# An expert loop with sixteen tile buffers instead of eight, and the closing additions shared by VectorE and GpSimd

**Profiler page.** One profiled execution on the slowest core, in us unless ns is written; L12 is line 12 of the kernel. 1 busy time (PEld: TensorE's weight loads), 2 busy tenths in 40 slices (PEclk: granted clock), 3 DMA queues, 4 the chain that ended last, 5 costly groups with the idle time before them and its releaser, 6 DMA issues.

```text
span 1108.2 us, 14538 instructions
## 1 busy us (share of the span) xinstructions
PE 720.6 (65%) x5050; PEld 413.9 (37%) x5050; DVE 582.8 (53%) x1010; ACT 477.4 (43%) x960; POOL 309.0 (28%) x378
## 2 busy tenths in 40 slices
PE   6977999999999999999874003533533543443540
PEld 4533443444434444443474003433433433433440
DVE  6896888888888888885277102211121121121125
ACT  5805776777767777777572002111111111111120
POOL 5921223232322222221047760121121111111130
PEclk9966999999999999998976556666666666666665
DMA  5775111111111111100001211000000000000006
GB/s 181 251 265 202 32 32 32 32 32 32 32 27 34 30 29 35 34 6 2 1 4 49 73 51 29 19 22 26 20 21 27 19 20 28 20 19 29 21 28 227
DMA packets 43003, 57.49 MB, mean 52 GB/s; under 512 B 7458, under 2 KB 30372, under 8 KB 42532
## 3 DMA queue, kind: packets, MB, share of 16 engines
q1 hardware_dynamic: 36544, 44.67, 13.8%
q0 software_dynamic: 4352, 8.99, 2.2%
q10 hardware_dynamic: 2036, 2.90, 0.7%
HBM read 31.83 MB, written 25.25 MB: 52 GB/s over the span
## 4 chain that ended last, share of the span: by engine, by line
PE 50%; DVE 14%; DMA 14%; ACT 8%; issue 8%; POOL 5%; SPq 1%; ACTq 0%; POOLq 0%; DVEq 0%
PE ps L1168 12%; PE ps L1190 11%; DMA y_rows<-y_sb,hs 7%; DVE neg L836 6%; PE ps L1132 6%; DMA hs<-slots 5%; ACT probs L639 4%; POOL slots L542 4%; PE ps L1328 3%; PE ps L1326 3%; PE ps L1327 3%; PE ps L1316 2%; PE ps L1349 2%; PE ps L1338 1%; DVE g_f L1020 1%
## 5 line engine op out<-in xcount | busy, mean ns | idle before, releaser
L836 DVE TENSOR_REDUCE neg<-ps 128x2 f32<-128x1024 f32 (+3 forms) x320 | 344.5, 1115 | 57.1 <-PE ps L1132 37.2
L639 ACT ACTIVATE probs<-ps 128x512 f32<-128x512 f32 (+2 forms) x640 | 321.5, 555 | 120.6 <-PE ps L1190 112.9
L1316 PE MATMUL ps<-identf,hs 128*128 128x128 f32 x72 | 23.5, 429 | 281.3 <-issue 195.2
L481 POOL TENSOR_SCALAR_AFFINE_SELECT probs<-probs 128x512 f32<-128x512 f32 x128 | 81.2, 634 | 363.2 <-ACT probs L639 363.2
L1168 PE MATMUL ps<-probs,v_unit 128*32 128x512 f32 (+3 forms) x1536 | 169.5, 515 | 0.2 <-POOL probs L481 0.2
L1190 PE MATMUL ps<-q,k 64*128 64x512 f32 (+3 forms) x768 | 156.9, 432 | 18.7 <-ACT probs L639 13.4
L549 POOL DMA_INDIRECT y_rows<-y_sb,hs x72 | 68.9, 957 | 347.3 <-DVE y_sb L1033 336.0
L1010 DVE TENSOR_TENSOR h_lo<-ps,h_hi 128x256 fp32r<-128x256 f32 x36 | 15.3, 425 | 284.2 <-ACT h_hi L720 284.2
L720 ACT ACTIVATE h_hi<-ps 128x256 fp32r<-128x256 f32 x36 | 13.8, 383 | 296.8 <-PE ps L1316 296.8
L1132 PE MATMUL ps<-k,q 64*128 64x512 f32 (+2 forms) x640 | 129.1, 435 | 11.3 <-DVE neg L836 7.4
L1190 PEld LDWEIGHTS ps<-q,k 64*128 64x128 f32 x768 | 70.5, 190 | 149.9 <-ACT probs L639 130.5
(11 more groups left out here) (159 smaller groups left out, 923.3 us busy)
## 6 DMA issues: line engine op xcount, KB each, us to landing
q<-q_split SPq DMA_DIRECT2D x64, 104.0 KB
k<-k_split SPq DMA_DIRECT2D x64, 96.0 KB
hs<-slots SPq DMA_DIRECT2D x72, 65.0 KB, 1.8
q_split<-qk_hi SPq DMA_DIRECT2D x16, 256.0 KB, 4.1
k_split<-qk_hi SPq DMA_DIRECT2D x16, 256.0 KB, 4.2
y_tok<-y_rows SPq DMA_DIRECT2D x8, 512.0 KB, 7.3
x_sb<-in_x SPq DMA_DIRECT2D x4, 512.0 KB, 4.3
q_split<-qk_lo SPq DMA_DIRECT2D x8, 256.0 KB, 4.1
```

Source lines behind the costliest of these rows:

```text
L481: nc.gpsimd.affine_select(out=tile, in_=tile, compare_op=ALU.is_ge, fill=0.0, base=0, pattern=[[0, G], [1, P]], channel_multiplier=-1).the ...
L639: nc.scalar.activation(probs[:, q % BUFS, heads[0]:heads[-1] + 1, off:], ps[:, at % SCORE_RING, 0:len(heads) * (CH - off)].rearrange("p (h ...
L836: nc.vector.tensor_reduce(dst, src, axis=X, op=ALU.max, negate=True).then_inc(S["emptied"], 1)
```

**Timings so far.**

| what | value |
|---|---|
| median of 3 runs | 1105.38 us (1103.45 to 1108.96) |
| the profiled execution | 1109.98 us, its span 1108.2 us |
| busy share of the span: PE, DVE, ACT, POOL | 65%, 53%, 43%, 28% |
| TensorE's busy share in the slices of the expert loop | 0.3 to 0.5 |
| granted clock, as a share of full speed: first 600 us, expert loop | 0.9, 0.6 |
| one GpSimd addition of 128 x 512 floats (line 519) | 1.28 us |
| one VectorE addition of the same size (line 1050) | 0.69 us |

**Reference program.**

```python
def _L0_ffn_ref(hidden_states, wg, w1, w3, w2):
    x = hidden_states.reshape(-1, H)
    router_logits = x @ wg.T
    probs = jax.nn.softmax(router_logits, axis=-1)
    topk_w, topk_idx = jax.lax.top_k(probs, TOP_K)                # 2 of 8
    topk_w = topk_w / jnp.sum(topk_w, axis=-1, keepdims=True)
    expert_w = jnp.sum(jax.nn.one_hot(topk_idx, E, dtype=x.dtype) * topk_w[..., None], axis=1)
    h1 = jnp.einsum('th,eih->tei', x, w1)
    h3 = jnp.einsum('th,eih->tei', x, w3)
    y = jnp.einsum('tei,ehi->teh', jax.nn.silu(h1) * h3, w2)
    out = jnp.einsum('te,teh->th', expert_w, y)
...
x = x + ga * attention(modulated layernorm of x)
h = _layernorm(x, axis=-1) * (1 + cb) + sb
x = x + gb * _L0_ffn_ref(h, wg, w1, w3, w2)
```

**Modification.**

`TB` goes from 8 to 16, so a load waits for the scatter of tile t-16. The larger `hs` and `y_sb` move to the other shared region of SBUF (in place of `y_tok`, which takes their old one), and the last waits on the scatters allow for 72 not being a multiple of 16. In the closing part VectorE keeps the even chunks and GpSimd takes the odd ones, each with one of the two buffers of `o_sb`.

```diff
-TB = 8
+TB = 16
...
-                    [("hs", [P, TB, ROW], F32), ("y_sb", [P, TB, D], F32),
-                     ("h_hi", [P, 2, 2, P], F32R), ("h_lo", [P, 2, 2, P], F32R), ("s_f", [P, 2, 2, I], F32),
+                    [("h_hi", [P, 2, 2, P], F32R), ("h_lo", [P, 2, 2, P], F32R), ("s_f", [P, 2, 2, I], F32),
...
-                     ("o_sb", [P, 2, CB, D], F32)])
+                    [("y_tok", [P, NCH, CB, TOP, D], F32), ("o_sb", [P, 2, CB, D], F32)])
...
         r2 = region([("probs", [P, BUFS, G, CH], F32), ("v_unit", [P, BUFS, NB, G, 32], F32)],
                     [("pay", [P, B, TOP, NB, ROW], F32)],
-                    [("y_tok", [P, NCH, CB, TOP, D], F32)],
+                    [("hs", [P, TB, ROW], F32), ("y_sb", [P, TB, D], F32)],
...
             for k in range(TB):
-                sp.wait_ge(y_sent[k], 16 * (TILES // TB))
+                sp.wait_ge(y_sent[k], 16 * ((TILES - 1 - k) // TB + 1))
...
+            pool.wait_ge(S["gb_kept"], 1)
+            for n, i in enumerate(range(1, NCH, 2)):
+                rows = y_tok[:, i, :, 0, :]
+                pool.wait_ge(y_loaded[i], 16)
+                nc.gpsimd.tensor_tensor(rows, rows, y_tok[:, i, :, 1, :], ALU.add).then_inc(S["sum_odd"], 1)
+                pool.wait_ge(S["sum_odd"], n + 1)
+                nc.gpsimd.tensor_tensor(rows, rows, gb_rows[:, i // 2].unsqueeze(1).broadcast_to([P, CB, D]), ALU.mult
+                                        ).then_inc(S["scaled_odd"], 1)
+                pool.wait_ge(S["scaled_odd"], n + 1)
+                if n:
+                    pool.wait_ge(out_written[1], 16 * n)
+                nc.gpsimd.tensor_tensor(o_sb[:, 1], rows, x_sb[:, CB * i:CB * (i + 1), :], ALU.add
+                                        ).then_inc(S["o_odd"], 1)
...
             dve.wait_ge(S["gb_kept"], 1)
-            for i in range(NCH):
+            for n, i in enumerate(range(0, NCH, 2)):
                 rows = y_tok[:, i, :, 0, :]
                 dve.wait_ge(y_loaded[i], 16)
...
-                if i >= 2:
-                    dve.wait_ge(out_written[i % 2], 16 * (i // 2))
-                nc.vector.tensor_tensor(o_sb[:, i % 2], rows, x_sb[:, CB * i:CB * (i + 1), :], ALU.add
-                                        ).then_inc(S[("o_even", "o_odd")[i % 2]], 1)
+                if n:
+                    dve.wait_ge(out_written[0], 16 * n)
+                nc.vector.tensor_tensor(o_sb[:, 0], rows, x_sb[:, CB * i:CB * (i + 1), :], ALU.add
+                                        ).then_inc(S["o_even"], 1)
```

More of the change, by code:

```diff
@@ L213, in build @@
                      for t in ((f"q{k}", [P, L], F32R), (f"k{k}", [P, 2, L], F32R))],
-                    [("hs", [P, TB, ROW], F32), ("y_sb", [P, TB, D], F32),
-                     ("h_hi", [P, 2, 2, P], F32R), ("h_lo", [P, 2, 2, P], F32R), ("s_f", [P, 2, 2, I], F32),
+                    [("h_hi", [P, 2, 2, P], F32R), ("h_lo", [P, 2, 2, P], F32R), ("s_f", [P, 2, 2, I], F32),
                      ("g_f", [P, 2, 2, I], F32), ("gt_hi", [P, 2, CH], F32R), ("gt_lo", [P, 2, CH], F32R),
-                     ("full_tiles", [1, E, B * NB], F32), ("passed", [1, TILES, E], F32), ("left_out", [1, TILES, E], F32),
-                     ("o_sb", [P, 2, CB, D], F32)])
+                     ("full_tiles", [1, E, B * NB], F32), ("passed", [1, TILES, E], F32), ("left_out", [1, TILES, E], F32)],
+                    [("y_tok", [P, NCH, CB, TOP, D], F32), ("o_sb", [P, 2, CB, D], F32)])
         q_s = [r1[f"q{k}"] for k in range(BUFS)]
-        hs, y_sb, h_hi, h_lo, s_f, g_f, gt_hi, gt_lo = (
-            r1[n] for n in ("hs", "y_sb", "h_hi", "h_lo", "s_f", "g_f", "gt_hi", "gt_lo"))
-        full_tiles, passed, left_out, o_sb = (r1[n] for n in ("full_tiles", "passed", "left_out", "o_sb"))
+        h_hi, h_lo, s_f, g_f, gt_hi, gt_lo = (
+            r1[n] for n in ("h_hi", "h_lo", "s_f", "g_f", "gt_hi", "gt_lo"))
+        full_tiles, passed, left_out, y_tok, o_sb = (r1[n] for n in ("full_tiles", "passed", "left_out", "y_tok", "o_sb"))
         r2 = region([("probs", [P, BUFS, G, CH], F32), ("v_unit", [P, BUFS, NB, G, 32], F32)],
                     [("pay", [P, B, TOP, NB, ROW], F32)],
-                    [("y_tok", [P, NCH, CB, TOP, D], F32)],
+                    [("hs", [P, TB, ROW], F32), ("y_sb", [P, TB, D], F32)],
                     [(f"qk_{part}1", [P, 2, 2, CH], F32R) for part in ("hi", "lo")])
-        probs, v_unit, pay, y_tok = (r2[n] for n in ("probs", "v_unit", "pay", "y_tok"))
+        probs, v_unit, pay, hs, y_sb = (r2[n] for n in ("probs", "v_unit", "pay", "hs", "y_sb"))
         r3 = region(
@@ L277, in build @@
             ht_mm hhi_done hlo_done up_mm silu_done g_done gt_mm gthi_done gtlo_done y_mm y_kept y_evac
-            sum_done scaled_done o_even o_odd""".split()
+            sum_done scaled_done sum_odd scaled_odd o_even o_odd""".split()
         S = {n: sem(n) for n in names}
@@ L1050, in _ @@
                 nc.vector.tensor_tensor(rows, rows, y_tok[:, i, :, 1, :], ALU.add).then_inc(S["sum_done"], 1)
-                dve.wait_ge(S["sum_done"], i + 1)
+                dve.wait_ge(S["sum_done"], n + 1)
                 nc.vector.tensor_tensor(rows, rows, gb_rows[:, i // 2].unsqueeze(1).broadcast_to([P, CB, D]), ALU.mult
                                         ).then_inc(S["scaled_done"], 1)
-                dve.wait_ge(S["scaled_done"], i + 1)
-                if i >= 2:
-                    dve.wait_ge(out_written[i % 2], 16 * (i // 2))
-                nc.vector.tensor_tensor(o_sb[:, i % 2], rows, x_sb[:, CB * i:CB * (i + 1), :], ALU.add
-                                        ).then_inc(S[("o_even", "o_odd")[i % 2]], 1)
+                dve.wait_ge(S["scaled_done"], n + 1)
+                if n:
+                    dve.wait_ge(out_written[0], 16 * n)
+                nc.vector.tensor_tensor(o_sb[:, 0], rows, x_sb[:, CB * i:CB * (i + 1), :], ALU.add
+                                        ).then_inc(S["o_even"], 1)
         @block.tensor
```

**Predicted.** The prediction took the expert loop to be bound by an HBM round trip, leaving TensorE's own work once hidden: 1105.4 - 260 (loop) + 17 (register reads) - 1 (closing additions) = 861 us, between 846 and 890 us.

**Outcome.** Faster: a run takes 23.6% less time than it did.

| kernel | median | profiled span |
|---|---|---|
| before | 1106.2 us (1103.45 to 1108.96, 4 runs) | 1108.2 us |
| changed | 845.25 us (844.68 to 845.34, 4 runs) | 843.5 us |

The ratio is 0.764, with a 95% interval of 0.762 to 0.766. The forecast was 861 us with a range of 846 to 890 us, so the direction and the mechanism of the gain held, and the time came out 16 us under the forecast, just outside the range.

What follows compares the result with a forecast made beforehand.

Steps and rivals of the forecast that it cites:

- The round trip through HBM sets the loop, and sixteen buffers hide it: Expert loop: compute, scatter, load chain sets 11.94 us a pair; sixteen buffers hide the round trip of some 8 us.
- The scatters' rate is no limit: Expert loop: GpSimd's two scatters take 2 x 0.957 us plus small gaps, about 2.5 us, below TensorE's own work.
- An iteration without the wait takes 3.5 us: Expert loop: TensorE's only iteration without a wait, 681.19 to 684.70 us, took 3.5 us at the high clock.
- 31 iterations are throttled: Expert loop: 31 throttled iterations, each going from 11.94 to 3.55 us, save 260 us.
- Reading registers is exposed twice, 17 us in all: TensorE's 24-register reads: exposed twice at 6 to 8 us, each followed by about 2 us of low clock; 17 us.
- Sharing the closing additions gains 1 us: Closing additions split between VectorE and GpSimd: 0 to 2 us of gain, taken as 1.

**Why the direction was right and the time too high.**

**What sets the outcome.** The kernel became 261 us faster because the ring of sixteen tiles takes the round trip of a buffer (scatter of the results, landing, load of the next tile, transposes) out of the expert loop. With eight buffers 32 of the 36 iterations waited for the scatter of the iteration just before and took 11.94 us in the mean; with sixteen they take 2.93 us. 32 x 9.01 = 288 us, less 21.5 us that are lost in two pauses, give the 267 us by which the loop is shorter in the traces. With sixteen buffers and the closing part left to VectorE the kernel took 839.6 us; with eight buffers and the closing part shared it took 1111.9 us, against 1106 us before. So the ring brings the whole gain.

**That it is a fixed round trip that the ring covers** was tested with other depths. From a scatter's start to the transposes that its landing allows there are 5.5 us, and from an iteration's first transposes to that scatter 4.64 us at the high clock: 10.17 us in all, measured as a period in a kernel with eight buffers whose waits were filled with matmuls. The buffers that an iteration's scatter frees are wanted by the transposes n - 3 iterations later in a ring of n pairs, so n - 3 iterations pass in that time. For twelve buffers, six pairs, that gives 3.4 us (3.51 measured between the pauses, kernel 866.3 us), for sixteen 2.0 us, which is less than TensorE's own 2.93 us, so the wait is gone. For ten buffers it gives 5.1 us with the high clock and 5.8 to 6.1 with the low one; 5.95 us were measured (kernel 934.9 us). A time in proportion to 1 / n would have been 8.0 and 9.6 us.

**How much of it is the clock.** With eight buffers and 24 additional matmuls in each wait, the granted clock was 0.98 in the loop instead of 0.64, an iteration took 10.17 instead of 11.94 us, and the kernel 1061.0 us. So of the 9.01 us a pair, 1.77 are the low clock (1.2 GHz) that followed each idle wait, and 7.24 the round trip itself. The Trainium skill describes this case in "TensorE: Matmul & The Clock Gate", section "HAM oscillation — how this bites in real kernels": a wait for a DMA between bursts of matmuls lets the clock fall, and each burst begins slowly. The traces agree: behind a wait of 6.67 us the transposes took 0.66 us, and behind the 1.40 us that were left of it 0.41 us.

**Steps of the prediction, one by one.**

- "The round trip through HBM sets the loop, and sixteen buffers hide it": right, as above. "The scatters' rate is no limit": right; with a wait left of 69 us in total for results, GpSimd is not the limit.
- "An iteration without the wait takes 3.5 us": this is the term that failed most. It entered the sum as 3.55 us, read from the one unthrottled iteration of the trace before, the first in which all four stages ran. That iteration held a wait of 0.26 us for VectorE, and its 3.5 us ran from the start of its first matmul to the end of its last, while the 11.94 us beside it ran from start to start. Seven consecutive iterations of the kernel after took 2.93 us each. That is 0.62 us an iteration, 19 us.
- "31 iterations are throttled": 32 were; the first of the waits, ahead of 691.43 us, stood before the stretch in which I counted. 9 us.
- "Reading registers is exposed twice, 17 us in all": the mechanism was right, the sum a little low. The two pauses cost 11.3 us (701.68 to 721.75, less three iterations) and 10.2 us: 7.2 and 7.0 us of reading, 2.3 and 1.4 us of low clock, and, not foreseen, 1.4 us each of waiting for a tile, because SyncE reads its own 24 row numbers in about 7.7 us while it should be issuing loads. 4.5 us more than forecast. That it is the reading was tested with 12 numbers at a time: the pauses were then 3.3 to 3.6 us, about half (kernel 848.6 us, as there were five pauses instead of two).
- "Sharing the closing additions gains 1 us": wrong in sign. It costs 5.6 us (845.25 against 839.62 us), and 6 us with eight buffers. The step took the two engines to be independent. VectorE's addition goes from 0.69 to 1.63 us while GpSimd adds, and GpSimd's from 1.26 to 1.6 or 1.7 us, so the additions ended no earlier: 27.5 us after the first load of results with two engines, 26.5 us with VectorE alone. The Trainium skill says in "SBUF — State Buffer", section "SBUF: two separate sides", that the two engines share a pair of ports which one instruction holds to its end while the other waits. The trace agrees only in part: additions with two SBUF inputs come out at one of each engine per 1.70 us ((834.40 - 827.61) / 4), between the 1.26 us of full overlap and the 1.26 + 0.69 = 1.95 us of strict turns. The greater part of the price, some 3.5 us, is a tail: 6.2 us from GpSimd's last addition to the end of the span, where there were 2.6 to 2.8 us behind VectorE's.

**The sum with the measured terms**: 1106.2 - 32 x 9.01 + 21.5 + 5.6 = 845.0 us; 845.25 us were measured. The errors went both ways: 19 and 9 us too little saved, against 4.5 us too little for the pauses and 6.6 us for the closing part. So luck brought the forecast nearer: with the pauses and the closing part priced as measured, and the rest as it was, it would have been 872 us, 27 us too high.

**What stays open.** What the core does in the 6.2 us behind GpSimd's last instruction isn't shown by any trace; the last transfer ends at about 839.3 us in the changed kernel, 4.2 us before the span does, and 0.8 us before it with VectorE alone. The long tail appears in both kernels examined whose last instruction is GpSimd's and in neither of those where it is VectorE's, but no run isolated it. The kernels with other ring depths and with filled waits were measured once each; their distances from the rivals (45 us and more) are far beyond the spread of the repeated kernels (1 to 8 us).

**What to carry to other kernels.**

Where a chain of waits runs store, load, compute, store through a ring of buffers, write down the length of the whole round and divide it by the iterations that the ring lets pass: the loop runs at the greater of that quotient and the busiest engine's own time, and a ring is deep enough once the quotient is the smaller, with something in reserve for pauses of the engine that issues the loads. Take the engine's own time from the sum of its back-to-back instructions in a full iteration, not from the one iteration that happened to run freely at the start, and compare start to start with start to start. And look at what the old wait was hiding (here register reads of 7.2 us each), because it becomes visible in the same moment.

**What the hardware showed that was not expected.**

- Reading numbers from SBUF into an engine's registers costs about 0.3 us a value: 7.0 to 7.2 us for 24 and 3.3 to 3.6 us for 12 on TensorE, and about 7.7 us for 24 on SyncE.
- Behind each of five pauses of 3.3 to 3.6 us TensorE's clock was low for most of the next iteration (granted clock 0.52 and 0.64 in two of them), at a cost of 1.8 to 2.5 us each; behind pauses of 1.4 us the transposes took 0.41 us and the clock stayed high.
- TensorE's higher clock did not shorten the chain to the scatter by as much as it shortened the matmuls (1.8 instead of 2.1 us): at the high clock VectorE is still busy with `gt_lo` (879.01 to 879.69 us) when its last input for `y_sb` is ready at 879.28 us (in the kernel with filled waits).
- With GpSimd's addition as the last instruction of the kernel, the span ended 6.2 us later (837.33 to 843.5, and 1107.06 to 1113.3 us).
